# New banks, slots and an opening for a gated cross-attention block, with the first tokens' statistics behind the keys' turn

**Profiler page.** The page is one execution under the profiler, slowest core; times in us unless marked ns, Lnnn a source line. Parts: engine busy times, 40 slices in busy tenths (PEclk is TensorE's granted clock), DMA queues, the critical chain, the costliest instruction groups (busy, mean ns, idle before and its releaser), DMA issues.

```text
span 503.5 us, 6796 instructions
## 1 busy us (share of the span) xinstructions
PE 431.9 (86%) x2177; PEld 357.0 (71%) x2177; DVE 307.7 (61%) x806; ACT 241.6 (48%) x569; POOL 245.2 (49%) x391
## 2 busy tenths in 40 slices
PE   7869957999869996899779996899689995996794
PEld 6757746988658884688558884788568884875583
DVE  3975885357565767557654777566654755464434
ACT  3467762426264555635354555635454545334102
POOL 2947766245465546545365646545365445322101
PEclk9988987899979999999979999999979997998798
DMA  7950305020013320420014310420022001100102
GB/s 256 373 231 2 107 0 169 0 85 0 2 42 128 109 83 0 167 85 2 0 55 137 104 65 1 168 83 1 1 83 86 1 0 42 44 0 2 75 8 90
DMA packets 11595, 36.32 MB, mean 72 GB/s; under 512 B 2336, under 2 KB 2336, under 8 KB 11424
## 3 DMA queue, kind: packets, MB, share of 16 engines
q1 hardware_dynamic: 11552, 35.81, 19.9%
HBM read 27.42 MB, written 8.39 MB: 71 GB/s over the span
## 4 chain that ended last, share of the span: by engine, by line
PE 54%; DVE 15%; POOL 12%; ACT 11%; issue 6%; DMA 0%; DVEq 0%; POOLq 0%; SPq 0%; ACTq 0%
PE ob L1249 11%; PE db L1249 10%; PE qb L1289 10%; PE lg L1249 6%; PE enc L1392 5%; ACT probs L651 5%; PE qb L1249 4%; ACT q_swap L539 3%; POOL q_swap L394 3%; POOL q_rot L400 3%; PE tp L1259 3%; POOL probs L447 2%; DVE probs L1027 2%; DVE st L867 2%; DVE pT_l L812 2%
## 5 line engine op out<-in xcount | busy, mean ns | idle before, releaser
L447 POOL TENSOR_SCALAR probs<-probs,lrec 128x256 f32<-128x256 f32 x128 | 61.2, 496 | 57.7 <-DVE lrec L1033 57.7
L651 ACT ACTIVATE probs<-probs,lmin 128x256 f32<-128x256 f32 x128 | 63.5, 497 | 34.2 <-DVE lmin L1027 34.1
L1289 PE MATMUL qb<-xT_h,wq_h 128*128 128x512 f32 x120 | 53.1, 442 | 25.8 <-DVE q_rot L912 24.3
L539 ACT ACTIVATE pT_h<-tp 128x512 fp32r<-128x512 f32 x64 | 34.6, 592 | 53.1 <-PE tp L1259 52.7
L1027 DVE CUSTOM_DVE_ANT_0 probs<-lg,bias,rs 128x256 f32<-128x256 f32 x128 | 54.3, 481 | 8.7 <-PE lg L1249 8.5
L345 POOL TENSOR_TENSOR xT_l<-xraw,xT_h 128x512 fp32r<-128x512 f32 x30 | 40.3, 1364 | 31.5 <-ACT xT_h L539 31.5
L812 DVE TENSOR_TENSOR eT_l<-enc,eT_h 128x512 fp32r<-128x512 f32 x32 | 22.1, 691 | 49.8 <-ACT eT_h L539 49.7
L394 POOL TENSOR_TENSOR q_swap<-q_swap,qtab 128x512 f32<-128x512 f32 x32 | 41.3, 1291 | 22.1 <-ACT q_swap L539 22.1
L362 POOL TENSOR_SCALAR ln2s<-mv 128x2 f32<-128x2 f32 x16 | 3.1, 191 | 98.9 <-DVE mv L932 98.9
L1289 PE MATMUL qb<-xT_l,wq_h 128*128 128x512 f32 x120 | 51.2, 427 | 0.0
L1289 PE MATMUL qb<-xT_h,wq_l 128*128 128x512 f32 x120 | 51.1, 426 | 0.0
(11 more groups left out here) (214 smaller groups left out, 1144.5 us busy)
## 6 DMA issues: line engine op xcount, KB each, us to landing
xraw<-in_x_dim_dram SPq DMA_DIRECT2D x16, 512.0 KB, 4.8
x<-in_x_tok_dram SPq DMA_DIRECT2D x16, 512.0 KB, 5.4
out_dram<-x SPq DMA_DIRECT2D x14, 512.0 KB, 2.6
xraw<-in_ctx_dim_dram SPq DMA_DIRECT2D x3, 512.0 KB, 3.8
xraw<-in_ctx_tok_dram SPq DMA_DIRECT2D x3, 512.0 KB, 4.6
probs<-in_q_w_dram SPq DMA_DIRECT2D x2, 512.0 KB, 8.5
ktab<-in_k_table_dram SPq DMA_DIRECT2D x4, 256.0 KB, 4.9
qtab<-in_q_table_dram SPq DMA_DIRECT2D x2, 512.0 KB, 10.6
```

Of the source, the lines that this page charges most:

```text
L447: pool.tensor_scalar(p, p, lrec[:, i % 2, qt:qt + 1], 1.0, ALU.mult, ALU.mult)\
L539: act.activation(dst, src, ACT.Copy, scale=scale).then_inc(s[done], 1)
L651: act.activation(p, p, ACT.Exp, bias=lmin[:, i % 2, qt:qt + 1], scale=-1.0, accum_out=lsum[:, i % 2, qt:qt + 1]).then_inc(s["ex_done"], 1)
L1289: last = pe.matmul(q_bank(n)[:, :], wq[p][:, k, h * HD:(h + 1) * HD], xT[home][q][:, k, :], start=(k == 0 and j == 0), stop=(k == KC - 1 a ...
```

**Old kernel.**

- time, median of 3 runs: 505.15 us (503.81 to 507.99)
- the profiled execution's own time: 505.22 us
- its span: 503.5 us
- TensorE (PE) busy: 431.9 us, 86%
- weight loads (PEld) busy: 357.0 us, 71%
- VectorE (DVE) busy: 307.7 us, 61%
- GpSimd (POOL) busy: 245.2 us, 49%
- ScalarE (ACT) busy: 241.6 us, 48%
- mean granted clock of TensorE: 0.937
- chain that ended last, by engine: PE 54%, DVE 15%, POOL 12%, ACT 11%, issue 6%

**Reference program.**

```python
def reference(x, ctx, mask, g_xattn, g_ffn, rms_scale, q_w, kv_w, out_w, router_w, lora_down, lora_up):
    ln = lambda a: (a - mean(a)) / sqrt(var(a) + 1e-5)
    xn, mn = rmsnorm(ln(x), rms_scale), rmsnorm(ctx, rms_scale)
    q = rope(einsum('BTD,NDH->BTNH', xn, q_w), pos=S + t) * 128 ** -0.5
    k, v = einsum('BSD,cKDH->cBSKH', mn, kv_w)
    probs = softmax(where(mask, q @ rope(k, pos=s), -2.38e38))
    x = x + tanh(g_xattn) * einsum('BTNH,NHD->BTD', probs @ v, out_w)
    y = ln(x)
    gates = softmax over the two largest of (y[:, 0, :] @ router_w.T)
    return x + tanh(g_ffn) * (y + einsum('bler,ehr,be->blh', y @ lora_down, lora_up, gates))
```

**Patch.** It is one change of many parts, which are the same in their kind: where an operation stands in its engine's queue, which bank it uses, and which engine does it.

- Banks: the query projection of head 3 of every chunk goes to `ob` (before, all but items 1 and 3 went to `qb`); the router uses `tp`; the product of output and down weights uses `db`; the mean of the second half of the query weights uses `ob`.
- Slots: the projection of head 3 stands ahead of the wait for head 2's copies; the last up product of a chunk (`up(c - 2, 3)`), its final additions, and the down product stand later, in the next pass; the next chunk's low parts stand in one piece on GpSimd.
- Opening: the second half of the query weights is loaded ahead of the context, and centred and rounded before the first attention; 20 idle transposes are gone; the low parts of the second query, down, up and output weights go from VectorE to GpSimd, and one of the two of the first context the other way. The first tokens' statistics (`ln1(0, ...)`) stand behind `keys_rope(0)` and `q_low(0)`. The output weights are scaled in a copy of their own.

The diff, cut to what the short path does:

```diff
 def q_bank(n):
-    return ob if n in (1, 3) else qb
+    return ob if n % NH == 3 or (n % 2 == 1 and n < 8) else qb
...
 def up_bank(c, t):
-    return (tp[0], tp[1], enc, db)[t] if c == N - 1 else (db, ob)[t % 2]
+    if c == N - 1:
+        return (tp[0], tp[1], enc, db)[t]
+    if c == N - 2 and t >= 2:
+        return (ob, lg[:, 0:512])[t - 2]
+    return (db, qb)[t % 2]
 def out_bank(c, t):
...
+    load(raw_q[:, 1], q_w[:, 1], "q_in1")
...
     def load_late():
         load(raw_dn, lora_down, "dn_in")
-        load(raw_up, lora_up, "up_in")
-        load(raw_q[:, 1], q_w[:, 1], "q_in1")
         for j, g in enumerate((g_xattn, g_ffn)):
             load(gates_in[:, j:j + 1], g.rearrange("(o n) -> o n", o=1).to_broadcast([P, 1]), "g_in")
         load(router32[:, :, :], router_w, "rt_in")
+    def load_later():
+        for half in (0, 1):
+            load(raw_late[:, half, 4:6, :], out_w_t[:, 2 * half:2 * half + 2, :], "wot_in")
+        load(raw_up, lora_up, "up_in")
         load(qtab[:, 1], q_table[:, 1], "tab_in1")
         load(raw_o, out_w, "wo_in")
-        for half in (0, 1):
-            load(raw_late[:, half, 4:6, :], out_w_t[:, 2 * half:2 * half + 2, :], "wot_in")
     def short():
         def group_of_batch(b):
...
         load_dims(1)
+        load_later()
         sp.wait_ge(s["c_done"], 2)
...
+    def wq_second_low():
+        for k in range(KC):
+            pool.wait_ge(s["wq_hi"], 4 + k + 1)
+            pool.tensor_tensor(wq[1][:, k, GK:2 * GK], raw_q[:, 1, k, :], wq[0][:, k, GK:2 * GK].bitcast(F32),
+                               ALU.subtract).then_inc(s["wq_ok"], 1)
...
+    def ctx_low(u, first, halves=(0, 1)):
+        for half in halves:
             two = slice(2 * half, 2 * half + 2)
...
-        ctx_low(0, True)
+        ctx_low(0, True, (0,))
+        q_sine(0)
         ctx_scale(0)
-        query(0)
+        q_sum(0)
+        wq_second_low()
         ln1_scale(0, 0)
         ln1_scale(0, 1)
         query(1)
         normalize(0)
+        query(2)
         x_low(1, 1, (0, 1))
         normalize(1)
-        query(2)
-        x_low(1, 1, (2,))
         query(3)
-        x_low(1, 1, (3,))
+        x_low(1, 1, (2, 3))
         normalize(2)
...
+        out_low(range(NH))
         query(7)
         for c in range(1, N):
             i, n = 4 * c, 4 * (c + 1)
             last, odd = c == N - 1, c % 2 == 1
-            if not last:
-                x_low(c + 1, (c + 1) % 2, (0, 1))
             normalize(i + 1)
             if not last:
-                x_low(c + 1, (c + 1) % 2, (2, 3))
+                x_low(c + 1, (c + 1) % 2, range(KC))
...
+    def out_high(heads):
         act.wait_ge(s["wo_in"], 16)
-        for h in range(NH):
-            copy(wo[0][:, h, :], raw_o[:, h, :], "wo_hi", t12[:, 0:1])
+        for h in heads:
+            copy(raw_o[:, h, :], raw_o[:, h, :], "wo_scaled", t12[:, 0:1])
+        for h in heads:
+            act.wait_ge(s["wo_scaled"], h + 1)
+            copy(wo[0][:, h, :], raw_o[:, h, :], "wo_hi")
     def out_down_high():
-        act.wait_ge(s["wod_full"], 1)
-        copy(wod[0][:, :, :], ob[:, :].rearrange("p (h n) -> p h n", h=NH), "wod_hi", t12[:, 0:1])
+        act.wait_ge(s["wod_full"], NH)
+        copy(wod[0][:, :, :], db[:, :].rearrange("p (h n) -> p h n", h=NH), "wod_hi", t12[:, 0:1])
...
         for c in range(1, N):
             i, n, u = 4 * c, 4 * (c + 1), c // 2 + 1
             last, odd = c == N - 1, c % 2 == 1
             tp_high(i)
+            if c == 1:
+                k_high(1, kT[1][0][:, :])
+            else:
+                q_high(i + 2)
+            exps(i + 1)
             q_high(i + 3)
             if not last:
                 x_high(c + 1, (c + 1) % 2, range(KC))
-            exps(i + 1)
-            e_high(i, "pv_full", i + 1)
             if not odd:
                 d_high(c - 1)
+            e_high(i, "pv_full", i + 1)
             tp_high(i + 1)
             exps(i + 2)
...
                 swap_halves(n)
             e_high(i + 1, "pv_full", i + 2)
+            if last:
+                y_high(c // 2)
             tp_high(i + 2)
             if not last:
                 q_high(n)
-            if odd:
+            if odd and not last:
                 y_high(c // 2)
             exps(i + 3)
             if not last:
...
             affine(c - 1, 0)
             if odd:
                 router_exp(c // 2)
+            if last:
+                d_high(c - 1)
             e_high(i + 2, "pv_full", i + 3)
             affine(c - 1, 1)
             tp_high(i + 3)
-            if odd:
+            if odd and not last:
                 d_high(c - 1)
             if keys_next(c):
                 v_high(u, v[u % 2][0])
-            if not last:
-                q_high(n + 1)
-                exps(n)
             if keys_next(c):
                 k_high(u, kT[u % 2][0][:, :])
             if not last:
+                exps(n)
                 swap_halves(n + 2)
+                q_high(n + 1)
+            e_high(i + 3, "pv_full", i + 4)
             affine(c - 1, 2)
             affine(c - 1, 3)
-            e_high(i + 3, "pv_full", i + 4)
             if not last:
-                q_high(n + 2)
...
+    def ctx_first_low():
+        two = slice(2, 4)
+        dve.wait_ge(s["c_hi"], 2)
+        low(cT[1][:, two, :], ctx_raw(True)[1][:, two, :], cT[0][:, two, :], "c_done")
...
+        wkv_low()
+        ctx_first_low()
         ctx_stats(0, True)
-        wkv_low()
         q_cos(0)
-        ln1(0, 0)
-        mask_bias(0)
-        ln1(0, 1)
+        centre_wq(1)
         keys_rope(0)
         q_low(0)
+        ln1(0, 0)
+        ln1(0, 1)
         k_low(0, kT[0][1][:, :], kT[0][0][:, :])
+        q_cos(1)
+        mask_bias(0)
         v_low(0, v[0][1], v[0][0])
-        q_cos(1)
         minima(0)
+        q_low(1)
         centre_down()
-        q_low(1)
-        centre_wq(1)
         inverses(0)
-        wq_low(1)
+        q_cos(2)
         minima(1)
+        tp_low(0)
+        q_low(2)
         inverses(1)
-        tp_low(0)
-        q_cos(2)
-        e_low(0)
-        tp_low(1)
-        q_low(2)
         q_cos(3)
         minima(2)
-        down_up_low()
+        q_low(3)
+        tp_low(1)
+        e_low(0)
         inverses(2)
-        q_low(3)
+        ln1(1, 0)
+        minima(3)
         e_low(1)
-        ln1(1, 0)
         q_cos(4)
-        minima(3)
+        out_down_low()
         tp_low(2)
         inverses(3)
+        ln1(1, 1)
         q_low(4)
+        e_low(2)
         q_cos(5)
-        e_low(2)
-        ln1(1, 1)
         minima(4)
         tp_low(3)
         inverses(4)
-        out_low()
+        ctx_stats(1, False)
+        mask_bias(1)
         q_low(5)
         q_cos(6)
-        ctx_stats(1, False)
-        mask_bias(1)
+        e_low(3)
         keys_rope(1)
-        e_low(3)
-        v_low(1, v[1][1], v[1][0])
         q_low(6)
         q_cos(7)
-        k_low(1, kT[1][1][:, :], kT[1][0][:, :])
-        out_down_low()
+        v_low(1, v[1][1], v[1][0])
         router_weights()
         for c in range(1, N):
             i, n, u = 4 * c, 4 * (c + 1), c // 2 + 1
             last, odd = c == N - 1, c % 2 == 1
+            if c > 1:
+                final(c - 2, 2)
             tp_low(i)
+            if c > 1:
+                final(c - 2, 3)
+            minima(i + 1)
+            if c == 1:
+                k_low(1, kT[1][1][:, :], kT[1][0][:, :])
+            else:
+                q_low(i + 2)
+            inverses(i + 1)
             q_low(i + 3)
-            minima(i + 1)
-            inverses(i + 1)
-            e_low(i)
             if not odd:
                 d_low(c - 1)
+            e_low(i)
             residual(c - 1, 0)
             ln2(c - 1, 0)
             residual(c - 1, 1)
             tp_low(i + 1)
+            minima(i + 2)
             ln2(c - 1, 1)
-            minima(i + 2)
             inverses(i + 2)
             if keys_next(c):
                 ctx_stats(u, False)
                 mask_bias(u)
-            if odd:
-                first_row(c // 2)
             if not last:
                 q_cos(n)
             e_low(i + 1)
+            if odd:
+                first_row(c // 2)
             residual(c - 1, 2)
+            if last:
+                y_low(c // 2)
             tp_low(i + 2)
             if not last:
+                ln1(c + 1, 0)
                 q_low(n)
             minima(i + 3)
-            if odd:
+            if odd and not last:
                 y_low(c // 2)
+            if last:
+                router_max(c // 2)
             ln2(c - 1, 2)
             inverses(i + 3)
             if not last:
-                ln1(c + 1, 0)
+                ln1(c + 1, 1)
                 q_cos(n + 1)
-            if odd:
+            if odd and not last:
                 router_max(c // 2)
-            e_low(i + 2)
+            if odd and not last:
+                e_low(i + 2)
             if odd:
                 router_gate(c // 2)
+            if last:
```

(212 more changed lines are left out.)

80 lines of the change are left out of this document (35 added, 45 removed).

**Outcome.** Change in run time: -13.3%.

| | before | after |
|---|---|---|
| time, median | 505.31 us (4 runs, 503.81 to 507.99) | 437.65 us (4 runs, 437.5 to 440.42) |
| ratio | 1 | 0.867, 95% interval 0.862 to 0.872 |
| span of the profiled execution | 503.5 us | 435.8 us |
| mean granted clock of TensorE | 0.937 | 0.990 |

A forecast was written before the change was run, and what follows sets the result against it. The prediction took TensorE as the busiest engine, with idle time that a better order could give back. Its sum was 505 - 16 - 3 - 4 + 5 = 487 us, with a range of 472 to 504 us.

The forecast's parts named there:

- two thirds of the 24.3 us as gained, 16 us: Projections wait 24.3 us, in six waits, for VectorE's cosine product reading the same bank; 16 us of it was forecast as gained.
- The final additions, 3 us: Up and down products wait 5.7 us for the final additions; half of it, 3 us, was forecast as gained.
- The 6 to 8 idle us in each 60: TensorE's idle time per 60 us stretch where the change acts, which an order could give back; about 50 us over seven.
- The opening, 4 us: From 30 to 40 us TensorE is busy 5.96 us; readying the second half of the query weights earlier should give 4 us.
- New waits, 5 us: Cost of 5 us: next tokens' low parts start later on GpSimd, which also takes over the weights' low parts.
- the rival by which the time would have been 515 us: Late low parts from GpSimd and ScalarE delay each chunk's first projection 4 us, 28 us over seven; slower by over 1%: 0.10.

**Why the prediction was wrong.**

The direction was right and the size far off: 18 us forecast, 67.7 measured. In the profiled executions 42.9 us of it are idle time of TensorE and 24.8 us its busy time. The forecast counted idle time alone, and less than half of what went.

**The main cause.** Most of the gain is the order of the ScalarE and VectorE queues at the turn from one pass of the loop to the next, together with the slots on TensorE that this order lets it use. Before, the copy and the cosine product that free a projection's bank, and behind them the final additions that free the up products' banks, stood in those in-order queues behind the rounding of a query which GpSimd had yet to rotate. TensorE waited up to 5.95 us. With the loop of after alone put into the kernel before, the time fell from 507.0 to 452.4 us. Put in part by part, the kernel took 503.8 us with the bank and slot of the fourth head's projection, 495.6 with the exponentials, copy and cosine product ahead of one query's rounding as well, 485.4 with the last up product and the final additions deferred, and 468.0 with a second query's rounding moved behind the release of the bank. The six passes c = 1 to 6 of the traces took 335.1 us before, 333.4, 321.7, 313.3 and 297.4 us with these parts one upon the other, and 291.8 us with the whole loop.

**"I take two thirds of the 24.3 us as gained, 16 us, since behind that wait the same serial steps of ScalarE, GpSimd and VectorE still stand."** These are TensorE's waits for the cosine product, and this is the step that failed. It took the chain behind the wait as given, and the change takes the chain apart: GpSimd's 2.6 us of rotation and the two parts of the query's rounding are gone from it, and the waits are 1.2 us in all after, 23.1 less instead of 16. With the order alone changed, on ScalarE and VectorE, the longest of them fell from 5.95 to 2.71 us and the kernel took 497.1 us. The forecast also put the gain down to the bank. The bank and slot alone gave 1 us (503.75 us, ratio 0.998), because the next product, now in the old bank, waited for the same cosine product and the one behind it for the first addition.

**The final additions, 3 us.** Mis-sized, because waits were priced one by one as the profile lists them. They were the next wait in line: as the first wait shrank, theirs grew from 5.7 to 19.4 us (both from 70 to 460 us), and moving them was worth 10.2 us, the second query's rounding behind them another 17.4. A table of waits shows only the last of several that end close together.

**The clock.** The sum had no term for it in the passes. Before, the granted clock stood at 0.96 over the six passes and fell to 0.50 around each of the four waits of 5.2 to 5.95 us; the projection behind one took 5.03 us instead of 2.8. After, it is 1.00. Over the kernel the matmuls took 22.4 us less for the same work, of which the clock is some 20 us by an estimate from the traces: TensorE was busy 47.0 us at a granted clock of 0.50 before and 3.4 us after. The 6 to 8 idle us in each 60, read as all that an order could give, left this out.

**The opening, 4 us.** It gave 14.7 us: that is the distance between the kernel with only the loop changed and the kernel after. In the traces TensorE is idle 20.0 us in it before and 12.6 after, and the clock rises from 0.89 to 1.00; the wait of 5.9 us for the low part of the second context (what remains of it beside its rounded part) is 1.2 us. Which of its parts does this was not tried, except one: with the first tokens' statistics put back ahead of the keys' rotation the kernel took 437.3 us, the same.

**New waits, 5 us.** None came in the passes, where TensorE is idle 5.3 us in all; in the opening there are two small ones of 1.9 and 0.8 us, at the first logits and at the turn of the second keys. The wait for the low parts of the tokens is 1.2 us in both kernels, all of it in the opening, although GpSimd is busy 256.9 us instead of 245.2. Such waits were also the rival by which the time would have been 515 us: they did not occur.

**The last pass.** It was left out of the sum, and with the tail it is 10 us shorter in the traces (75 to 65 us, cut at whole us). Its gain is not that of the parts above: with all four in, this stretch still took 73.0 us, with TensorE's waits of 3.2, 2.7 and 1.6 us as before, and with the whole loop of after 63.0 us, with none over 1.2 us. So of what lies between the kernel of 468.0 us and that of 452.4, some 10 us is the last pass and 5.6 us the six passes. In the last pass the router's own banks and earlier turn, the up products' new banks and the earlier low parts lie together; they were not tried one by one. Nor were, in the six passes, the places of the keys, the statistics and the tokens' low parts.

**What to carry to other kernels.**

Follow a wait back past the instruction that ends it, and ask what stands ahead, in its in-order queue, of the operation that frees the shared bank. Here it was work that needed a third engine, and another bank only moved the wait. By the Trainium skill, its page "PSUM — Partial Sum Buffer", section "Engine vs sequencer instructions", the queues of ScalarE, VectorE and GpSimdE are strict FIFO; the trace agrees, with a copy at 140.4 us whose source had been ready since about 133.5 us. Parts of a schedule don't add: bank and slot together gave 1 us in the old order, and the slot taken out of the new one cost some 14 us, so neither "alone from before" nor "taken out of after" is its value. And where waits of 5 to 6 us are removed from TensorE, add to the sum what the matmuls behind them lose to the clock, here 2.2 us on a projection of 2.8.

**What the runs showed of the hardware.**

Over the passes, the clock follows the longest waits. In the kernel with the second query's rounding moved, waits of up to 1.5 us remain in the passes and the granted clock there is 1.00; with waits of 3.2 us put back into after, it is 0.98 over the passes; with waits of up to 5.95 us, in the kernel before, it is 0.96, and each of the four waits of 5.2 us and more has a stretch at 0.50 beside it. In between, the same program also meets the drop in some of its waits and not in others: in the kernel after with the wait put back, the first matmul behind equal waits of 3.15 us took 0.77 us in one pass and, in another, 0.47 us:

```profile
125.21 0.77 PE L1345 MATMUL ob<-xT_h,wq_h 128*128 128x512 f32 x1 [3.15 <-DVE q_rot L953]
...
228.53 0.47 PE L1345 MATMUL ob<-xT_h,wq_h 128*128 128x512 f32 x1 [3.16 <-DVE q_rot L953]
```

Waits of 2.33 us met it once in three. In the kernel with bank, order and final additions, such a wait stands ahead of the first down product of three passes; the first matmul behind it took 0.79 us once, where the granted clock is 0.50 from 148 to 150 us, and 0.50 us, at full clock, twice:

```profile
147.72 0.79 PE L1253 MATMUL db<-xT_h,wdn_h 128*128 128x512 f32 x1 [2.33 <-DVE x L982]
```

In one place even shorter waits met it. In the last pass of after, a wait of 1.2 us and one of 0.5 us have only four small transposes of the router between them; the granted clock is 0.50 from 394 to 396 us, and eight transposes took 1.60 us that take 1.04 at full clock:

```profile
391.31 0.38 PE L1312 MATMUL tp<-ident,wd 2*128 2x2 f32 x4 [1.21 <-DVE wd L978]
392.15 1.60 PE L1312 MATMUL tp<-ident,probs 128*128 128x128 f32 x8 [0.47 <-DVE yT_l L858]
```
